# One interleaved order of work between two layers, and a token shift by transfers

**Profiler page.** How to read it: one execution, slowest core, us unless ns; L and a number is a source line. 1 busy time by engine, 2 the same in 40 slices (tenths; PEclk the granted TensorE clock), 3 DMA queues, 4 the chain that set the end, 5 groups by cost and what they waited for, 6 DMA issues and landing times. The chain is left out here.

```text
span 1321.3 us, 29306 instructions
## 1 busy us (share of the span) xinstructions
PE 1181.3 (89%) x10690; PEld 683.2 (52%) x10690; DVE 973.7 (74%) x1945; ACT 908.6 (69%) x2461; POOL 657.9 (50%) x860
## 2 busy tenths in 40 slices
PE   3999988999986488898999999986799989899988
PEld 2677754677753253333333333331477766577755
DVE  7888745778756968689899999852677755677845
ACT  2888834788831466785878778885588863688852
POOL 4887638777613246311011331133777736777821
PEclk9999989999987767898999999997899999899989
DMA  7111100111100000000000100000011100011101
GB/s 238 26 34 33 34 1 5 33 33 27 32 1 4 1 2 2 2 2 2 1 2 1 65 2 2 2 2 1 15 32 33 34 17 1 21 33 34 26 18 32
DMA packets 22036, 29.34 MB, mean 22 GB/s; under 512 B 5117, under 2 KB 13159, under 8 KB 21639
## 3 DMA queue, kind: packets, MB, share of 16 engines
q1 hardware_dynamic: 21831, 27.35, 8.3%
q0 software_dynamic: 64, 0.13, 0.1%
HBM read 9.97 MB, written 1.05 MB: 8 GB/s over the span
## 5 line engine op out<-in xcount | busy, mean ns | idle before, releaser
L1338 DVE TENSOR_REDUCE arena<-banks 128x1 f32<-128x512 f32 (+3 forms) x640 | 343.8, 602 | 52.6 <-PE banks L1746 28.6
L990 ACT ACTIVATE arena<-banks 128x512 f32<-128x512 f32 (+3 forms) x640 | 294.3, 544 | 76.7 <-PE banks L1774 76.0
L801 ACT ACTIVATE arena<-banks,arena 128x128 f32<-128x128 f32 x512 | 228.5, 475 | 0.5
L596 POOL TENSOR_TENSOR arena<-arena,nhalf 128x16 f32<-128x16 f32 x64 | 187.4, 2928 | 5.3
L1746 PE MATMUL banks<-arena 64*128 64x512 bf16 (+3 forms) x640 | 175.8, 373 | 11.3 <-DVE arena L1338 4.2
L1774 PE MATMUL banks<-arena 64*128 64x512 bf16 (+3 forms) x640 | 170.0, 365 | 16.1 <-DMA arena<-arena 8.5
L733 POOL TENSOR_SCALAR_AFFINE_SELECT arena<-arena 128x128 f32<-128x128 f32 x256 | 70.3, 292 | 210.7 <-ACT arena L990 206.6
L1790 PE MATMUL banks<-arena 128*16 128x512 f32 (+3 forms) x1280 | 152.8, 550 | 1.9 <-POOL arena L733 1.5
L1774 PEld LDWEIGHTS banks<-arena 64*128 64x128 bf16 x640 | 47.0, 94 | 154.6 <-ACT arena L990 120.6
L1104 DVE TENSOR_REDUCE arena<-banks 128x8 f32<-128x1024 f32 x64 | 78.4, 1226 | 57.5 <-PE banks L1394 57.5
L1052 DVE TENSOR_TENSOR arena<-banks,arena 128x512 f32<-128x512 f32 x128 | 88.1, 689 | 34.6 <-ACT arena L791 17.1
(11 more groups left out here) (177 smaller groups left out, 2424.9 us busy)
## 6 DMA issues: line engine op xcount, KB each, us to landing
arena<-arena SPq DMA_DIRECT2D x124, 128.0 KB, 2.4
arena<-c_rot SPq DMA_DIRECT2D x1, 2048.0 KB, 8.8
wqkv<-L_ffn_wqkv SPq DMA_DIRECT2D x2, 768.0 KB, 6.3
arena<-c_rot SPq DMA_DIRECT2D x1, 1536.0 KB, 8.8
xm<-L_attn_x SPq DMA_DIRECT2D x2, 512.0 KB, 4.9
arena<-arena SPq DMA_DIRECT2D x64, 3.0 KB
out<-xm SPq DMA_DIRECT2D x4, 256.0 KB, 2.3
w<-L_ffn_w SPq DMA_DIRECT2D x2, 341.0 KB
```

Source lines behind the costliest of these rows:

```text
L596: nc.gpsimd.tensor_tensor(rn[:, (n + 1) % 4], ss[:, (n + 1) % 4], nhalf[:, 0:16], ALU.pow).then_inc(s_qk_rnorm, 1)
L801: last = sc.activation(prob[:, r, p, :], psum[5 + r][:, p * P:(p + 1) * P], ACT.Exp, bias=nm[:, n % 2, r, p:p + 1], scale=rn[:, n % 4, 2 * ...
L990: sc.activation(pb[:, n % 8, 0:w], psum[psB[n % 3]][:, 0:w], ACT.Exp).then_inc(s_b_exp, 1)
L1338: ve.tensor_reduce(mpart[:, 4 * CH[ch][0] + h, k, c:c + 1], psum[ring_bank[ev, n]][:, 0:w], AX.X, ALU.max).then_inc(s_a_max, 1)
```

**Old kernel.**

- time, median of 3 (lowest to highest): 1323.98 us (1320.93 to 1325.39)
- the profiled execution: its time, its span: 1323.03 us, 1321.3 us
- busy TensorE, VectorE, ScalarE, GpSimd: 1181.3 us (89%), 973.7 us (74%), 908.6 us (69%), 657.9 us (50%)
- mean granted TensorE clock, as a share of full: 0.939

**Task.**

```python
def _layer(x, wqkv, qs, ksc, wo, lg, lb, w1, b1, w2, b2):
    h = shift_token(x)                 # upper 64 of the 128 columns come from the token before
    q, k, v = split_heads(h @ wqkv)    # 8 heads of 64
    q, k = rotary_xpos(l2norm(q) * qs, l2norm(k) * ksc)
    o = local_attention(q, k, v)       # windows of 64: own and previous
    x = x + o @ wo
    h = shift_token(x)
    h = (h - mean(h)) / sqrt(var(h) + 1e-05) * lg + lb
    a, g = split(h @ w1 + b1, 2)
    return x + (a * gelu(g)) @ w2 + b2
x = x + 0.5 * ffn(layernorm(x))        # layers 0 and 1
x = x + attn(layernorm(x))
x = x + 0.5 * ffn(layernorm(x))        # layers 2 and 3
```

**Modification.** The turns T-2 to T of the attention, the feed-forward and the first turns of the next layer are taken out of the loops and written down for each engine as one list of steps: `into_next` where a layer of the same stack follows, `to_end` where none does. `up` becomes `gate` and `value`, each with its own semaphore, and `values` is issued for each half of the heads by itself. Waits move from the step functions into the lists. `shift_h`, `right_ev` and the shift matrices go; two transfers for each group copy the previous tokens' upper columns from `xa` to `hb`.

```diff
-            def shift_h(L, g):
-                ...
-                for f in range(2):
-                    last = te.matmul(psum[2][:, 0:G * 64], shift[:, f], x_in[:, 1 + G * g - f:1 + G * (g + 1) - f, 64:128], start=f == 0, stop=f == 1)
-                last.then_inc(s_h_shift, 1)
...
+            def h_previous(L, g):          # on the sync engine's queue
+
+                Gk = NG * L + g
+                sp.wait_ge(s_attn_add, T * L + G * (g + 1))
+                if Gk > 1:
+                    sp.wait_ge(s_h_norm, Gk - 1)
+                x_in = xa[L % 2][:, :, DIM // 2:]
+                sp.dma_start(hb[1:P, g % 2, :, DIM // 2:], x_in[0:P - 1, 1 + G * g:1 + G * (g + 1)]).then_inc(s_h_prev[g % 2], 16)
+                sp.dma_start(hb[0:1, g % 2, :, DIM // 2:], x_in[P - 1:P, G * g:G * (g + 1)]).then_inc(s_h_prev[g % 2], 16)
...
             def stats(L, g):
                 dve.wait_ge(s_h_left, Gk + 1)
-                dve.wait_ge(s_h_right, Gk + 1)
+                dve.wait_ge(s_h_prev[g % 2], 32 * (Gk // 2 + 1))
...
+            def gate(L, g, h):
+                pe.wait_ge(s_hn_Tev, NG * L + g + 1)
+                te.matmul(psum[UP[(g + h) % 2][0]], w1[:, L % DEPTH, HT_ + h * P:HT_ + (h + 1) * P], hnT[:, g % 2], start=True, stop=True).then_inc(s_ff_gate, 1)
...
+            def into_next(L):              # TensorE
+                scores(L, T - 2)
+                ...
+                values(L, T - 2, 0)
+                project_o(L, T - 3)
+                pe.wait_ge(s_hn_Tev, NG * (L + 1) - 3)
+                norm_T(L, 1)
+                value(L, 0, 0)
+                transpose_o(L, T - 2)
+                transpose_p(L, T - 1, 0)
+                ...
+                value(L, 0, 1)
+                pe.wait_ge(s_o_ev, T * (L + 1) - 1)
+                values(L, T - 1, 0)
+                gate(L, 0, 0)
+                values(L, T - 1, 1)
+                project_o(L, T - 2)
+                gate(L, 0, 1)
+                transpose_o(L, T - 1)
+                ...
+                down(L, 0)
+                value(L, 1, 0)
+                value(L, 1, 1)
+                pe.wait_ge(s_ff_gelu, HC * NG * (L + 1) - 8)
+                gate(L, 1, 2)
+                transpose_x(L + 1, 0)
+                ...
+                gate(L, 2, 0)
+                ...
+                project_k(L + 1, 0)
+                ...
+                down(L, 3)
+                ...
+            def into_next(L):              # VectorE
+                ...
+                add_out(L, T - 1)
+                hidden(L, 0, 2)
+                stats(L, 3)
+                ff_out(L, 0)
+                hidden(L, 1, 0)
+                ...
```

More of the change, by code:

```diff
@@ L509, in _, with previous_values @@
                 sp.dma_start(lb[:], I["L0_ffn_ln_b"].rearrange("l k -> k l")).then_inc(s_weights_in, 16)
[L511 to L520, removed]
+            def previous_values(L, t):
+                K = T * L + t
+                sp.wait_ge(s_v_ev, K + 1)
+                if K > 1:
+                    sp.wait_ge(s_pv0, K - 1)
+                    sp.wait_ge(s_pv1, K - 1)
+                if t > 0:
+                    sp.dma_start(vm[0:64, t % 2], va[64:128, (t - 1) % 3]).then_inc(s_v_prev[t % 2], 16)
+                sp.dma_start(vm[64:128, t % 2], va[0:64, t % 3]).then_inc(s_v_prev[t % 2], 16)
@@ new lines, in into_next, with to_end @@
+            def into_next(L):
+                h_previous(L, 0)
+                h_previous(L, 1)
+                h_previous(L, 2)
+                previous_values(L, T - 1)
+                h_previous(L, 3)
+                previous_values(L + 1, 0)
+                previous_values(L + 1, 1)
+            def to_end(L):
+                h_previous(L, 0)
+                h_previous(L, 1)
+                h_previous(L, 2)
+                previous_values(L, T - 1)
+                h_previous(L, 3)
@@ L522, in _, with layer @@
+            def layer(L):
+                for t in range(2 if L % DEPTH else 0, T - 1):
+                    previous_values(L, t)
+                if (L + 1) % DEPTH:
+                    into_next(L)
+                else:
+                    to_end(L)
             for L in range(DEPTH):
-                previous_values(L)
+                layer(L)
             for ev, n in sched:
@@ L588, in attend, with q_add, k_add @@
+            def q_add(L, t):
+                K = T * L + t
+                pool.wait_ge(s_q_rope, K + 1)
+                if K > 0:
+                    pool.wait_ge(s_q_T, K)
+                nc.gpsimd.tensor_tensor(qk[:, 0:INNER], ra[:, 0:INNER], rb[:, 0:INNER], ALU.add).then_inc(s_q_sum, 1)
+            def k_add(L, t):
+                pool.wait_ge(s_k_rope, T * L + t + 1)
+                nc.gpsimd.tensor_tensor(ra[:, INNER:], ra[:, INNER:], rb[:, INNER:], ALU.add).then_inc(s_k_sum, 1)
             def attend(L, n):
-                K = T * L + n
@@ new lines, in into_next @@
+            def into_next(L):
+                h_left(L, 0)
+                inverse_norms(L, T - 1)
+                k_scale(L, T - 1)
+                h_rstd(L, 0)
+                h_left(L, 1)
+                h_left(L, 2)
+                tables(L + 1, [0])
+                h_rstd(L, 1)
+                h_rstd(L, 2)
+                tables(L + 1, [1])
+                tables(L + 1, [2])
+                x_bias(L, 0)
+                tables(L + 1, [3])
+                tables(L + 1, [4])
+                tables(L + 1, [5])
+                h_left(L, 3)
+                x_bias(L, 1)
+                tables(L + 1, [T - 10])
+                tables(L + 1, [T - 9])
+                tables(L + 1, [T - 8])
+                tables(L + 1, [T - 7])
+                tables(L + 1, [T - 6])
+                tables(L + 1, [T - 5])
+                h_rstd(L, 3)
+                tables(L + 1, [T - 4])
+                tables(L + 1, [T - 3])
+                x_bias(L, 2)
+                k_add(L + 1, 0)
+                inverse_norms(L + 1, 0)
+                k_scale(L + 1, 0)
+                x_bias(L, 3)
+                q_add(L + 1, 0)
+                no_keys(L + 1)
+                k_add(L + 1, 1)
+                inverse_norms(L + 1, 1)
+                k_scale(L + 1, 1)
+                tables(L + 1, [T - 2])
+                q_add(L + 1, 1)
+                tables(L + 1, [T - 1])
+                q_add(L + 1, 2)
+                k_add(L + 1, 2)
@@ new lines, in to_end @@
+            def to_end(L):
+                h_left(L, 0)
+                inverse_norms(L, T - 1)
+                k_scale(L, T - 1)
+                h_rstd(L, 0)
+                h_left(L, 1)
+                h_rstd(L, 1)
+                h_left(L, 2)
+                h_rstd(L, 2)
+                h_left(L, 3)
+                x_bias(L, 0)
+                x_bias(L, 1)
+                h_rstd(L, 3)
+                if L == DEPTH - 1:
+                    ln_rstd(NG + 0, 0)
+                x_bias(L, 2)
+                if L == DEPTH - 1:
+                    ln_rstd(NG + 1, 1)
+                x_bias(L, 3)
+                if L == DEPTH - 1:
+                    ln_rstd(NG + 2, 2)
+                    ln_rstd(NG + 3, 3)
@@ L663, in _ @@
+            def layer(L):
+                if L == DEPTH:
+                    att_zero()
+                for n in range(1 if L % DEPTH else -2, T - 2):
+                    attend(L, n)
+                if (L + 1) % DEPTH:
+                    into_next(L)
+                else:
+                    to_end(L)
             att_zero()
@@ L839, in attend @@
                 if 0 <= n - 1 < T:
-                    act.wait_ge(s_prob_T1, K)
-                    sc.copy(pT[:, 1].rearrange("p a b -> p (a b)"), psum[1]).then_inc(s_prob_Tev1, 1)
+                    p_out(L, n - 1, 1)
                 if 0 <= n + 1 < T:
@@ L867, in gelu, with into_next @@
                 u = HC * (NG * L + g) + h
-                act.wait_ge(s_ff_up, 2 * u + 1)
+                act.wait_ge(s_ff_gate, u + 1)
                 if u >= HC:
                     act.wait_ge(s_ff_hid, u - HC + 1)
-                sc.activation(gl[:, h], psum[UP[u % 2][0]], ACT.Gelu,
+                sc.activation(gl[:, h], psum[UP[(g + h) % 2][0]], ACT.Gelu,
                               bias=b1[:, L % DEPTH, HC + h:HC + h + 1]).then_inc(s_ff_gelu, 1)
+            def into_next(L):
+                q_out(L, T - 1)
+                p_out(L, T - 3, 1)
+                o_out(L, T - 4)
+                exps(L, T - 2, 0)
+                v_out(L, T - 1)
+                exps(L, T - 2, 1)
+                p_out(L, T - 2, 0)
+                o_out(L, T - 3)
+                p_out(L, T - 2, 1)
+                norm_ev(L, 0)
+                exps(L, T - 1, 0)
+                exps(L, T - 1, 1)
+                o_out(L, T - 2)
+                p_out(L, T - 1, 0)
+                norm_ev(L, 1)
+                p_out(L, T - 1, 1)
+                gelu(L, 0, 0)
+                o_out(L, T - 1)
+                gelu(L, 0, 1)
+                gelu(L, 0, 2)
```

(339 more changed lines are left out.)

390 lines of the change are left out of this document (115 added, 275 removed).

**Predicted.** TensorE bounds the kernel when it has work, hand-over chains when it has none. Filling idle parts gives 30 us, removed shift products 7, less 3 for transfers: 34 us, so 1290 us, 8 chances in 10 for 1270 to 1317.

**After the run.** Slower: a run takes 0.93% more time than it did.

The kernel is slower: 1336.93 us median (1333.32 to 1337.47) against 1324.68 us, a ratio of 1.0093 with a 95% interval of 1.0072 to 1.0114. The forecast was 1290 us.

What follows compares the result with a forecast made beforehand.

Steps and rivals of the forecast that it cites:

- That TensorE was starved between the layers, and that interleaving fills the gaps: Between layers and at ends of layers 1 and 3: 50 us idle and lost clock, about 60% back, 30 us.
- The price of the transfer: Feed-forward token shift: a transfer lands after 2.4 us, against 1.03 us product and 0.38 us copy; 3 us subtracted.
- That three of four groups have their tokens long before: Feed-forward token shift: three of each four groups have their tokens long before the transfer; only the last doesn't.
- The last group: Fourth group's token shift: its tokens are not there long before, so its transfers are waited for; 3 us subtracted.
- The shift products' worth: TensorE, feed-forward: about 0.9 us saved for each of 16 groups, eight in dense stretches, so 7 us.
- The way to the other side: All four layer ends: last group's two transfers hold VectorE, 3 us more each, nothing filled, 1336 us; slower given 0.10.

**Why the prediction was wrong.**

The main cause of the slower kernel is the shape of one transfer. The token shift of the feed-forward was moved from TensorE products to a transfer of 127 partitions, which only about one of the 16 DMA engines works off (DMA share 0.08, 18 GB/s); it can be read some 9.5 us after its issue. In each of the four layers VectorE stands for it above all at the first of four groups of tiles (6.9 us) and at the last (8.8 us), and TensorE stands behind VectorE. The forecast was 1290 us, a gain. With nothing changed but this transfer cut into 112 and 15 partitions, the kernel took 1270.0 us in place of 1336.9, and 1325.3 before.

- **That TensorE was starved between the layers, and that interleaving fills the gaps: right, and too small.** The forecast counted 50 us of idle time and lost clock at the four ends of layers and gave the new order 60% of it, 30 us. With the shift products kept, the new order alone took 1276.8 us, 48.5 us under the kernel before. Between two layers, from the scores of tile 14 to those of the next layer's tile 2, the time went from 91.6 to 75.7 us: 15.9 of the 18.7 us that the forecast had counted there came back. The ends of layers 1 and 3 gave 9.5 and 8.0 us, more than the 5.5 and 7.3 us counted from one 15 us stretch each. So two sizes were off: the 60%, and the ends, which held more waiting than those two stretches. (The 50 us also charge the low clock to idle time; on busy time alone the same rows give about 46.)

- **The price of the transfer: the step that failed.** The forecast took 2.4 us from issue to landing, "a transfer of this kind", from a row of 128 KB transfers. Those have 64 partitions of 2 KB; the new one has 127 partitions and almost the same bytes, and its data could be read after 9.5 us. The sum took 3 us off for it; it cost 66.9 us against the cut transfer. By stage that is 16.8 and 16.1 us on the two ways from a layer into the next (90.0 to 73.2 us, 89.9 to 73.8 us) and 17.9 and 16.0 us at the two ends (79.2 to 61.3 us, 73.2 to 57.2 us), about the same in all four layers. In the trace VectorE's statistics (the normalisation's first step, once for each of 16 groups) waited 74.6 us in all (32.2 put down to the transfer, 42.4 to "issue"), and 16.8 us (4.4 and 12.4) with the transfer cut. TensorE's waits right behind VectorE's came to 44.1 us, and at the same steps to 1.5 us with the transfer cut. The last tile's value rows, which stand in the queue behind the transfers of three groups, were issued at 175.8 us in the first layer, and at 163.0 us with the transfer cut; TensorE waited 3.9 us for such rows in all. How the 66.9 us divide between the late data and the queue that is held up was not measured apart. The granted clock, 0.930 against 0.953 in the mean, goes with the idle time.

  The Trainium skill, in "DMA: Bandwidth & Descriptors", section "Why a DMA increments its semaphore by 16 and not by 1", says that a transfer from this queue runs on the largest number of engines up to 16 that divides its slowest dimension: 1 for 127 partitions. The trace agrees for 127 partitions (share 0.08), and the cut into 112 and 15 spreads (share up to 0.92); other counts were not tried.

- **That three of four groups have their tokens long before: true of the tokens, not of the transfers.** Group 0's tokens were there many tiles earlier, but its transfer is issued at 153.3 us, behind the value rows of tile 14, and VectorE wants it at 155.9. It waited 6.9 us, and groups 1 and 2, queued behind that transfer, cost 3.3 and 0.8 us more in the first layer. The forecast had put all this at nothing. With the cut transfer, which can be read 3.6 us after its issue, the same order leaves 1.0 us of wait.

- **The last group: right in kind, wrong in size.** The sum had 3 us for its wait in the whole kernel; it was 8.8 us in each of the four layers, 35.2 us in all, and TensorE stood 5 us for it each time. With the cut transfer 3.8 us are left in the first layer, which TensorE hardly feels (0.26 us of idle before the next layer's first transpose in place of 4.92).

- **The shift products' worth: right.** The forecast gave 7 us for taking them from TensorE. The new order took 1276.8 us with the products and 1270.0 with the cut transfers, 6.8 us. The times of the two don't overlap (1276.1 to 1278.1 us and 1264.6 to 1270.3 us), though the intervals of their ratios to the kernel before just touch.

- **The way to the other side had the right place and time for the wrong reason.** This rival of the forecast named the last group's transfers holding VectorE, with 1336 us; 1336.9 came out. But it had 3 us for each end and nothing filled. In fact the filling gave 48.5 us, and the transfers ate that and more. That the number came out is luck.

Nothing else in the new order takes its gain away: with the token shift left out altogether the kernel took 1268.2 us, which can't be told from the 1270.0 us with the cut transfer.

**What to carry to other kernels.**

Price a transfer by its shape, not by its bytes: look for a row with the same partition count, and where a shifted copy has an awkward one such as 127, cut it into counts that spread (112 and 15 here). Look at the DMA share in the microseconds in which it runs: the 0.08 here, little more than 1/16, was a transfer that left nearly all engines unused. Before an interleaved order is judged, put the other part of the change back by itself: here one part gained 48 us and the other hid it.

**What the runs showed of the hardware that was not expected.**

- A one-partition transfer of 1 KB behind the 127-partition one held the sync engine's queue 6.4 to 6.6 us at its issue, in all 16 cases (median 6.51 us); behind the cut one the same transfer took 0.69 us in the median. So the slow transfer also delays whatever stands next in that queue. In the old order with the same transfer, that cost TensorE 18.7 us of waits for value rows in four layers, on top of VectorE's 27.6 us.
- A wait of TensorE cost more than its length. After it had stood 4.92 us, up to 198.57 us, one feed-forward product of 128x512 took 1.92 us at 198.84 us, where 1.02 us is usual: the granted clock was 0.50 from 197 to 202 us, the lower of its two levels, 1.2 in place of 2.4 GHz. In the kernel with the cut transfer, which had no such wait there, the same stretch ran at a granted clock of 1.00.
- The attention between the two halves, which the change does not touch, went from 502.8 to 505.8 us (420.53 to 923.35, 425.23 to 931.00), and was 506.8 and 506.3 in the new order with the cut transfers and with the products. But in the new order without any shift it was 502.5, and in the old order with the transfers 501.1, so neither the order nor the transfers alone explain it. Each is one execution; why is open.
